# Six pieces of a weight on GpSimd's queue, idle products around the conditioner, and a last store in halves

## The chip, the cores and the metric

One Trainium2 chip. The kernel runs on all 8 NeuronCores, each with its own share of the batch (16 of 128 sequences) and its own copy of the weights; the cores do not talk to each other. The metric is the device time of the slowest core in microseconds. A profiled execution gives a span for each core, from its first to its last instruction, and the time of the execution, which is a little longer.

## The reference

`x` is (128, 64, 256): 128 sequences of 64 tokens; `cond` is (128, 256). Two layers follow each other.

```python
# layer 0: a rank-8 mixer whose factors come from the condition
h = gelu(layernorm(cond) @ W1 + b1)
a1, b1_, a2, b2_ = split(h @ W2 + b2, 4)        # each (B, 256, 8) a sequence
y = gelu((x . a1) . b1_)
x = (y . a2) . b2_ + x
# layer 1: a transformer block with FiLM
h = rmsnorm(x) * (1 + scale1(cond)) + shift1(cond)
x = x + softmax(Q(h) K(h)^T / 16) V(h) @ proj + bias
h = rmsnorm(x) * (1 + scale2(cond)) + shift2(cond)
x = x + gelu(h @ mlp_w1 + b) @ mlp_w2 + b
```

All is float32. The four factors `a1`, `b1_`, `a2`, `b2_` are called factors 0 to 3 below; `W2` (256 by 8192, 8 MB) is the conditioner's second weight.

## The kernel before, in words

**Transfers.** All loads and stores are issued by SyncE (`sp`), on one queue. `W2` comes in 16 pieces of 512 KB, named (m, k, odd): factor m (0 to 3), half k of the contraction (0 or 1), and even or odd ranks. A piece is 128 rows of 4 KB and has its own semaphore. SyncE's order is: `cond` (16 KB), piece (0,0,0), the head (306 KB: first weight, bias columns, the transposed condition), the bias rows `b2` (32 KB), the other three pieces of factor 0, `x_t` (1 MB), the twelve pieces of factors 1 to 3, the first FiLM weight, `qk`, `v_t_proj`; then a wait for factor 0 (`factor_mm`), because `mlp_w1` lands where its pieces lay; then `mlp_w1`, the second FiLM weight, `mlp_w2`. At the end come four stores of 256 KB, each when VectorE has finished it (`out_done`).

**GpSimd** (`pool`) sets constants at the start (identity, selectors, epsilon columns, `hid` and the matrix of ones `ones_f`), then waits for the last factor, clears `pt_sb`, and multiplies the FiLM gains.

**TensorE's list** around the change: two transposes of the normalized condition (L826), the hidden products (L843), the opening of factors 0 and 1 with their bias rows (`factor_open`, L836), a tiny constant product (L1062), and then the factors. `factor(m, k, odd)` (L891) waits for its piece and adds four products of 32 columns into the factor's PSUM tile; each float32 product is two instructions in the trace, so a piece shows as x8. Between the factors stand the mixer's steps, in this order: `a_transpose(0)`, `to_rank(0)` (L917, the first reader of `x_t`), factor 1, `order_b(0)` (L926), (2,0,0), `from_rank(0)` (L934), the rest of factor 2, (3,0,0), `a_transpose(1)` (L904), (3,0,1), `to_rank(1)`, (3,1,0), (3,1,1), `order_b(1)`, `film_products(0)` (L947), `from_rank(1)`, then weight products, norms and `film_products(1)`, which needs the second FiLM weight; the attention of four chunks of 256 tokens and the MLP follow. ScalarE evacuates each factor (L436) and does the four `mixer_gelu` (L444) between `from_rank(0)` and `to_rank(1)`; it evacuates factor 2 after them. `keep_busy(n)` (L1054) issues n products of the ones with themselves into a PSUM tile that nobody reads; it stands in a few places ahead of factor 3's later pieces and of the MLP.

Of the kernel before, what the change touches and what calls it, by code (L numbers as in the profile page):

```python
# [27 lines left out]
P = 128  # L28
# [25 lines left out]
def build_program(nc):  # L54
# [17 lines left out]
    with ctx:  # L72
# [3 lines left out]
        def sem(name):  # L76
            return ctx.enter_context(nc.semaphore(name))
# [4 lines left out]
        def w2c_sb(m):  # L82
            return stream[:, m, :].rearrange("p (k o g d) -> p k o g d", k=KT, o=2, g=R // 2)
# [142 lines left out]
        out_stored = sem("out_stored")  # L226

        memset_done = sem("memset_done")
        ident_made = sem("ident_made")
        sel_made = sem("sel_made")  # L230
        order_made = sem("order_made")
# [111 lines left out]
        @block.sync  # L343
        def _(sp):
            sp.dma_start(cond_sb[:, :], cond_d).then_inc(cond_in, 16)
            for m in range(4):
                for k in range(KT):
                    for odd in range(2):
                        sp.dma_start(w2c_sb(m)[:, k, odd], w2c_d[m, k, odd]).then_inc(w2c_in[m][k][odd], 16)  # L349
                        if (m, k, odd) == (0, 0, 0):  # L350
                            sp.dma_start(head_sb[:, :], rows_d).then_inc(head_in, 16)
                            sp.dma_start(b2_sb[:, :, :], b2_d).then_inc(b2_in, 16)
                if m == 0:
                    sp.dma_start(x_t[:, :, :, :], x_d).then_inc(x_in, 16)
            sp.dma_start(film_raw[0][:, :, :], film_d[0]).then_inc(film_in[0], 16)
            sp.dma_start(qk_sb[:, :, :, :], qk_d).then_inc(qk_in, 16)
            sp.dma_start(vp_in_sb[:, :, :, :], vp_d).then_inc(vp_in, 16)
            sp.wait_ge(factor_mm, 1)
            sp.dma_start(w1_raw, w1_d).then_inc(w1_in, 16)
            sp.dma_start(film_raw[1][:, :, :], film_d[1]).then_inc(film_in[1], 16)  # L360
            sp.dma_start(w2_raw, w2_d).then_inc(w2_in, 16)
            for p in range(NP):
                for d in range(KT):
                    sp.wait_ge(out_done, KT * p + d + 1)
                    sp.dma_start(out_d[p, d], out_sb[p][d]).then_inc(out_stored, 16)
            sp.wait_ge(out_stored, 16 * NP * KT)

        @block.gpsimd
        def _(pool):  # L370
            pool.memset(ident[:, :], 0.0).then_inc(memset_done, 1)
            pool.memset(sel[:, :], 0.0).then_inc(memset_done, 1)
            pool.memset(chunk_order[:, :], 0.0).then_inc(memset_done, 1)
            pool.memset(eps_ln[:, :], 1e-5).then_inc(memset_done, 1)
            pool.memset(eps_rms[:, :], 1e-6).then_inc(memset_done, 1)
            pool.wait_ge(memset_done, 5)
            pool.affine_select(out=ident[:, :], in_=ident[:, :], compare_op=ALU.not_equal, fill=1.0, base=0,
                               pattern=[[-1, P]], channel_multiplier=1).then_inc(ident_made, 1)

            pool.affine_select(out=sel[:, :], in_=sel[:, :], compare_op=ALU.not_equal, fill=1.0, base=0,  # L380
                               pattern=[[-1, R], [0, B]], channel_multiplier=1).then_inc(sel_made, 1)
            pool.affine_select(out=chunk_order[:, :].rearrange("p (c r b) -> p c r b", c=NCH, r=R),
                               in_=chunk_order[:, :].rearrange("p (c r b) -> p c r b", c=NCH, r=R),
                               compare_op=ALU.not_equal, fill=1.0, base=0, pattern=[[-NB, NCH], [-B, R], [-1, NB]],
                               channel_multiplier=1).then_inc(order_made, 1)
            pool.memset(hid[:, :, :, :], 0.0).then_inc(memset_done, 1)
            pool.memset(ones_f[:, :], 1.0).then_inc(memset_done, 1)

            def gain(f, c):

                if f == 0:
                    pool.wait_ge(x1_done, c + 1)
                else:
                    pool.wait_ge(x2_done, KT * (c + 1))
                pool.wait_ge(film_done[f], 2 * KT)
                to = (h1, h2)[f][c]
                pool.tensor_tensor(per_seq(to), per_seq(x1[c]), of_film(f, 0, c), ALU.mult).then_inc(gain_done[f], 1)  # L397

            pool.wait_ge(factor_mm, 4)
            for c in range(NCH):  # L400
                pool.memset(pt_sb[c][:, :, :], 0.0).then_inc(pt_cleared, 1)
            for f in range(2):
                for c in range(NCH):
                    gain(f, c)
# [3 lines left out]
        def _(act):  # L408
# [91 lines left out]
            def gelu_tile(n):  # L500
                p, j = MLP[n]
                act.wait_ge(u_mm, n + 1)
                if p == 0:
                    if n >= UR:
                        act.wait_ge(d_mm, n - UR + 1)
                    act.activation(gelu_hi[:, n % UR, :], u_slot[n % UR][:, :], ACT.Gelu,
                                   bias=cols["mlp_b1"][:, j:j + 1]).then_inc(gelu_hi_done, 1)
                if n >= UR:
                    act.wait_ge(gelu_lo_done, n - UR + 1)
                act.activation(gelu_f[:, n % UR, :], u_slot[n % UR][:, :], ACT.Gelu,  # L510
                               bias=cols["mlp_b1"][:, j:j + 1]).then_inc(gelu_done, 1)
# [72 lines left out]
            gelu_tile(13)  # L584
            gelu_tile(14)
            gelu_tile(15)

        @block.vector
        def _(dve):  # L590
# [12 lines left out]
                                  cols["ln_b"][:, k:k + 1], ALU.mult, ALU.add).then_inc(ln_done, 1)  # L603
            dve.wait_ge(ident_made, 1)
            dve.tensor_reduce(own_c[:, :], ident[:, :].rearrange("p (r b) -> p b r", b=NB), AX.X, ALU.add).then_inc(own_made, 1)
            dve.wait_ge(memset_done, 7)
            for k in range(KT):
                dve.tensor_scalar(qb_rep[:, k, :], ones_f[:, :], cols["q_b"][:, k:k + 1], None, ALU.mult).then_inc(derived, 1)
                for n, b in enumerate(("q_b", "k_b", "v_b")):
# [205 lines left out]
        def _(pe):  # L815
# [4 lines left out]
                return pe.matmul(outp, w_hi, r_lo, start=False, stop=stop)  # L820

            pe.wait_ge(ident_made, 1)
            pe.wait_ge(cond_step, 3)
            for k in range(KT):
# [3 lines left out]
            def factor_open(m):  # L829

                if m < 2:
                    pe.wait_ge(sel_made, 1)
                    pe.wait_ge(b2_in, 16)
                else:
                    pe.wait_ge(factor_out, m - 1)
                pe.matmul(factor_ps[m], sel[:, :], b2_sb[:, m, :], start=True, stop=False)  # L836

            pe.wait_ge(ln_done, KT)
            pe.wait_ge(head_in, 16)  # L840
            for j in range(KT):
                for k in range(KT):
# [205 lines left out]
                last.then_inc(d_mm, 1)  # L1048

            def keep_busy(n):

                for _ in range(n):
                    pe.matmul(ps_q[0][:, 0:P], ones_f[:, :], ones_f[:, :], start=True, stop=True)  # L1054

            factor_open(0)
            factor_open(1)
            pe.wait_ge(hid_done, 2 * KT)
# [17 lines left out]
            factor(2, 0, 1)  # L1076
            factor(2, 1, 0)
            factor_open(3)
            factor(2, 1, 1)
            factor(3, 0, 0)  # L1080
            a_transpose(1)
            pe.wait_ge(const_done, 1)
            keep_busy(2)
            factor(3, 0, 1)
            to_rank(1)
# [126 lines left out]
```

## Time and profile before

| | |
|---|---|
| three runs | 124.51, 125.19, 138.61 us; median 125.19 |
| profiled execution | 124.07 us |
| its spans | 120.0 to 122.3 us; slowest core 7 |
| TensorE busy on core 7 | 108.5 us, 89% of the span |
| VectorE, ScalarE, GpSimd busy | 59.5, 58.4, 13.2 us |
| moved by transfers | 15.15 MB, mean 124 GB/s over the span |

A busy share is of the whole span; the transfers fall almost wholly into the first 45 us. In the rows further down a timeline row begins with the start and the duration in us and ends, in brackets, with the idle time of the engine before it and what ended that. The granted clock of TensorE is given as a share of its full speed.

### The profile page before, as it was taken

The numbers are of one execution on the slowest core, as the hardware profiler recorded it, in microseconds if no ns is written. First come the engines' busy times: TensorE is split into PE (matmuls) and PEld (weight loads), VectorE is DVE, ScalarE is ACT, GpSimd is POOL, SyncE is SP. The second block draws the span as 40 slices with busy tenths as digits, with TensorE's granted clock in tenths as the row PEclk, the third lists the DMA queues.
The fourth block names the chain that finished last, engine by engine and source line by source line (L and its number), as shares of the span: only waits on it lengthen the run. The fifth ranks groups of instructions, "written<-read, shape, count | busy, mean of one in ns | idle before, by whom it ended". The sixth has DMA issues, their size and how long they took to land.

```text
span 122.3 us, 1896 instructions; the slowest of 8 cores (120.0 to 122.3 us)
## 1 busy us (share of the span) xinstructions
PE 108.5 (89%) x708; PEld 79.2 (65%) x708; DVE 59.5 (49%) x132; ACT 58.4 (48%) x124; POOL 13.2 (11%) x26
## 2 busy tenths in 40 slices
PE   0159969996999999999997999999999999999990
PEld 0057423341546768877786888788888888888860
DVE  1170011000111999758389999293486648262521
ACT  4502010037302789965658769694999044412000
POOL 7000000000003393000016003040000000000000
PEclk9999999999679999889999999999999999999999
DMA  2899999999999980000000000000000040000004
GB/s 84 225 280 322 301 339 331 330 339 352 350 324 350 339 301 21 5 5 0 0 0 0 5 0 0 0 0 0 0 0 0 5 172 0 0 0 0 3 0 172
DMA packets 4088, 15.15 MB, mean 124 GB/s; under 512 B 472, under 2 KB 488, under 8 KB 3696
## 3 DMA queue, kind: packets, MB, share of 16 engines
q1 hardware_dynamic: 4080, 15.04, 37.4%
q8 instruction: 5, 0.08, 0.2%
q14 instruction: 3, 0.02, 0.1%
HBM read 13.99 MB, written 1.05 MB: 123 GB/s over the span
## 4 chain that ended last, share of the span: by engine, by line
PE 70%; DMA 16%; SPq 8%; DVE 3%; issue 1%
DMA stream<-cond_w 16%; SPq L349 6%; PE ps_q L990 6%; PE ps_c L974 6%; PE ps_q L818 6%; PE ps_q L820 6%; PE ps_q L819 6%; PE ps_c L818 6%; PE ps_c L819 6%; PE ps_c L820 6%; PE ps_q L852 3%; PE ps_c L1015 2%; PE ps_c L962 2%; PE ps_q L1054 2%; PE ps_q L891 2%; PE ps_c L1000 2%
## 5 line engine op out<-in xcount | busy, mean ns | idle before, releaser
L510 ACT ACTIVATE x_sb<-ps_q,head_sb 128x512 f32<-128x512 f32 x16 | 11.0, 689 | 11.4 <-PE ps_q L820 11.4
L725 DVE TENSOR_TENSOR gelu_lo<-x_sb,gelu_hi 128x512 fp32r<-128x512 f32 x16 | 11.6, 724 | 7.1 <-ACT x_sb L510 6.1
L397 POOL TENSOR_TENSOR stream<-stream,film_sb 128x512 f32<-128x512 f32 x8 | 10.0, 1265 | 34.5 <-DVE stream L715 30.6
L891 PE MATMUL ps_q<-stream,hid 128*32 128x256 f32 x128 | 12.8, 528 | 1.0 <-DMA stream<-cond_w 1.0
L818 PE MATMUL ps_q<-h_hi,w_hi 128*128 128x512 f32 x32 | 13.0, 405 | 0.0
L820 PE MATMUL ps_q<-h_lo,w_hi 128*128 128x512 f32 x32 | 12.5, 391 | 0.0
L819 PE MATMUL ps_q<-h_hi,w_lo 128*128 128x512 f32 x32 | 12.5, 390 | 0.0
L820 PE MATMUL ps_c<-gelu_lo,w_hi 128*128 128x512 f32 x32 | 12.4, 389 | 0.0
L818 PE MATMUL ps_c<-gelu_hi,w_hi 128*128 128x512 f32 x32 | 12.4, 389 | 0.0
L819 PE MATMUL ps_c<-gelu_hi,w_lo 128*128 128x512 f32 x32 | 12.4, 389 | 0.0
L891 PEld LDWEIGHTS ps_q<-stream,hid 128*32 128x32 f32 x128 | 4.3, 143 | 7.3 <-issue 4.5
L630 DVE COPY a_sb<-ps_c 128x256 f32<-128x256 f32 x2 | 0.8, 424 | 16.2 <-PE ps_c L904 16.2
L990 PE MATMUL ps_q<-vp_sb,stream 128*128 128x257 f32 x32 | 8.2, 399 | 0.0
L974 PE MATMUL ps_c<-stream,g_sb 128*128 128x256 f32 x32 | 8.2, 400 | 0.0
L674 DVE TENSOR_TENSOR stream<-stream,film_sb 128x512 f32<-128x512 f32 x8 | 7.0, 873 | 0.3
L436 ACT ACTIVATE b_rows<-ps_q 128x256 f32<-128x256 f32 x2 | 0.8, 383 | 13.1 <-PE ps_q L891 13.1
L974 PEld LDWEIGHTS ps_c<-stream,g_sb 128*128 128x128 f32 x32 | 6.2, 197 | 1.1 <-issue 0.2
L820 PEld LDWEIGHTS ps_q<-h_lo,w_hi 128*128 128x128 f32 x32 | 6.0, 188 | 1.3
L722 DVE CAST gelu_hi<-x_sb 128x512 fp32r<-128x512 f32 x8 | 3.4, 428 | 7.1 <-PE ps_c L820 5.1
L820 PEld LDWEIGHTS ps_c<-gelu_lo,w_hi 128*128 128x128 f32 x32 | 6.0, 188 | 1.3
L818 PEld LDWEIGHTS ps_c<-gelu_hi,w_hi 128*128 128x128 f32 x32 | 6.0, 188 | 1.3
L819 PEld LDWEIGHTS ps_c<-gelu_hi,w_lo 128*128 128x128 f32 x32 | 6.0, 188 | 1.2
(128 smaller groups left out, 182.6 us busy)
## 6 DMA issues: line engine op xcount, KB each, us to landing
stream<-cond_w SPq DMA_DIRECT2D x16, 512.0 KB, 16.0
stream<-mlp_w SPq DMA_DIRECT2D x2, 1024.0 KB, 21.0
x_sb<-x_t SPq DMA_DIRECT2D x1, 1024.0 KB, 12.5
film_raw<-film SPq DMA_DIRECT2D x2, 512.0 KB, 19.1
out_t<-gz SPq DMA_DIRECT2D x4, 256.0 KB, 2.1
qk_sb<-qk_t SPq DMA_DIRECT2D x1, 512.0 KB, 19.0
vp_in_sb<-v_t_proj SPq DMA_DIRECT2D x1, 512.0 KB, 19.1
head_sb<-cond_head SPq DMA_DIRECT2D x1, 306.0 KB, 5.3
```

The source lines that it names most:

```text
L349: sp.dma_start(w2c_sb(m)[:, k, odd], w2c_d[m, k, odd]).then_inc(w2c_in[m][k][odd], 16)
L397: pool.tensor_tensor(per_seq(to), per_seq(x1[c]), of_film(f, 0, c), ALU.mult).then_inc(gain_done[f], 1)
L510: act.activation(gelu_f[:, n % UR, :], u_slot[n % UR][:, :], ACT.Gelu, bias=cols["mlp_b1"][:, j:j + 1]).then_inc(gelu_done, 1)
L674: dve.tensor_tensor(per_seq(h), per_seq(h), of_film(n, 1, c), ALU.add).then_inc(h_done[n], 1)
L725: dve.tensor_tensor(gelu_lo[:, n % UR, :], gelu_f[:, n % UR, :], f32(gelu_hi[:, n % UR, :]), ALU.subtract).then_inc(gelu_lo_done, 1)
L818: pe.matmul(outp, w_hi, r_hi, start=start, stop=False)
L819: pe.matmul(outp, w_lo, r_hi, start=False, stop=False)
L820: return pe.matmul(outp, w_hi, r_lo, start=False, stop=stop)
L852: last = pe.matmul(half(ps, d), lhs[:, j, d * P:(d + 1) * P], rhs[:, j, :], start=(j == 0), stop=(j == KT - 1))
L891: last = pe.matmul(factor_ps[m][32 * g:32 * g + 32, :], hid[:, k, odd, :], w2c_sb(m)[:, k, odd, g, :], start=False, stop=ends)
L974: last = pe.matmul(half(ps_c[c], e), g_sb[:, k, e * P:(e + 1) * P], h1[c][:, k, :], start=(k == 0), stop=(k == KT - 1))
L990: last = pe.matmul(v_ps[c][j], h1[c][:, k, j * P:(j + 1) * P], vp_sb[:, k, :], start=(k == 0), stop=(k == KT - 1))
```

## The change

1. The odd pieces of factors 1 to 3, six of 512 KB, are issued by GpSimd on its own queue, after its constants. SyncE keeps the even pieces and all of factor 0; its order is otherwise the same.
2. `ones_f` is set first on GpSimd, with a semaphore of its own. TensorE issues six idle products before the conditioner's transposes, six before the hidden products, and two more before and two behind (2,1,1); the wait for `const_done` moves ahead of them, since the idle products overwrite the tile that holds the constant.
3. The last of the four stores is split by rows: SyncE stores rows 0 to 63, ScalarE rows 64 to 127.

```diff
         def _(sp):
...
-                    for odd in range(2):
-                        sp.dma_start(w2c_sb(m)[:, k, odd], w2c_d[m, k, odd]).then_inc(w2c_in[m][k][odd], 16)
-                        if (m, k, odd) == (0, 0, 0):
-                            sp.dma_start(head_sb[:, :], rows_d).then_inc(head_in, 16)
-                            sp.dma_start(b2_sb[:, :, :], b2_d).then_inc(b2_in, 16)
+                    sp.dma_start(w2c_sb(m)[:, k, 0], w2c_d[m, k, 0]).then_inc(w2c_in[m][k][0], 16)
+                    if m == 0:
+                        sp.dma_start(w2c_sb(m)[:, k, 1], w2c_d[m, k, 1]).then_inc(w2c_in[m][k][1], 16)
+                    if (m, k) == (0, 0):
+                        sp.dma_start(head_sb[:, :], rows_d).then_inc(head_in, 16)
+                        sp.dma_start(b2_sb[:, :, :], b2_d).then_inc(b2_in, 16)
...
-                    sp.dma_start(out_d[p, d], out_sb[p][d]).then_inc(out_stored, 16)
-            sp.wait_ge(out_stored, 16 * NP * KT)
+                    rows = slice(0, P // 2) if (p, d) == (NP - 1, KT - 1) else slice(0, P)
+                    sp.dma_start(out_d[p, d, rows], out_sb[p][d][rows]).then_inc(out_stored, 16)
+            sp.wait_ge(out_stored, 16 * (NP * KT + 1))
...
         def _(pool):
+            pool.memset(ones_f[:, :], 1.0).then_inc(ones_made, 1)
             pool.memset(ident[:, :], 0.0).then_inc(memset_done, 1)
...
             pool.memset(hid[:, :, :, :], 0.0).then_inc(memset_done, 1)
-            pool.memset(ones_f[:, :], 1.0).then_inc(memset_done, 1)
+            for m in range(1, 4):
+                for k in range(KT):
+                    pool.dma_start(w2c_sb(m)[:, k, 1], w2c_d[m, k, 1]).then_inc(w2c_in[m][k][1], 16)
...
             gelu_tile(15)
+            act.wait_ge(out_done, NP * KT)
+            act.dma_start(out_d[NP - 1, KT - 1, P // 2:], out_sb[NP - 1][KT - 1][P // 2:]).then_inc(out_stored, 16)
...
-            dve.wait_ge(memset_done, 7)
+            dve.wait_ge(ones_made, 1)
...
+            pe.wait_ge(ones_made, 1)
+            keep_busy(6)
             pe.wait_ge(ident_made, 1)
             pe.wait_ge(cond_step, 3)
...
             pe.wait_ge(ln_done, KT)
+            keep_busy(6)
             pe.wait_ge(head_in, 16)
...
             factor_open(3)
+            pe.wait_ge(const_done, 1)
+            keep_busy(2)
             factor(2, 1, 1)
+            keep_busy(2)
             factor(3, 0, 0)
             a_transpose(1)
-            pe.wait_ge(const_done, 1)
             keep_busy(2)
```

## Rows read from the trace of the kernel before

**Rows 1.** The list of cores: span and mean granted clock.

```profile
core 7: 122.3 us, clock 0.979
```

**Rows 2.** The chain of waits, core 7: start, length, what.

```profile
11.08 19.45 DMA stream<-cond_w
...
118.39 1.43 DVE gz L734 x2
```

**Rows 3.** Windows, core 7: length, engines' busy times, granted clock, DMA share, GB/s.

```profile
0.00:4.00 4.00, 0.00 (x0) 0.00 (x0) 0.80 (x3) 2.01 (x4) 2.15 (x14) 1.00 0.45 147
4.00:16.50 12.50, 8.88 (x51) 5.64 (x52) 2.53 (x15) 2.20 (x6) 0.00 (x0) 1.00 0.97 282
...
16.50:25.80 9.30, 8.28 (x62) 3.11 (x62) 0.85 (x2) 0.70 (x2) 0.00 (x0) 1.00 1.00 332
25.80:35.00 9.20, 8.16 (x89) 3.90 (x88) 0.42 (x1) 3.80 (x7) 0.00 (x0) 0.81 1.01 347
33.00:36.00 3.00, 3.00 (x32) 1.48 (x24) 0.42 (x1) 0.00 (x0) 0.00 (x0) 0.68 1.02 328
```

**Rows 4.** The timeline of core 7: TensorE's and ScalarE's steps that are named.

```profile
12.24 3.64 PE L891 MATMUL ps_q<-stream,hid 128*32 128x256 f32 x32
...
17.59 1.94 PE L917 MATMUL ps_c<-x_sb,a_sb 128*32 128x256 f32 x16 [0.52 <-DVE a_sb L630]
...
20.61 3.64 PE L891 MATMUL ps_q<-stream,hid 128*32 128x256 f32 x32
...
27.16 2.07 ACT L444 ACTIVATE gz<-ps_c 128x512 f32<-128x512 f32 x4 [1.29 <-PE ps_c L934]
...
30.00 0.38 ACT L436 ACTIVATE a_rows<-ps_q 128x256 f32<-128x256 f32 x1 [0.77 <-PE ps_q L891]
...
31.15 0.44 PE L904 MATMUL ps_c<-chunk_order,a_rows 128*128 128x128 f32 x2
...
31.42 0.95 PE L1054 MATMUL ps_q<-ones_f 128*128 128x128 f32 x4
...
33.16 1.92 PE L917 MATMUL ps_c<-gz,a_sb 128*32 128x256 f32 x16
...
45.91 0.64 PE L947 MATMUL ps_c<-film_raw,head_sb 128*32 128x128 f32 x16
```

**Rows 5.** The second FiLM weight: its issue (timeline, core 7), and its landing (line L360).

```profile
24.78 1.55 SPq L360 DMA_DIRECT2D film_raw<-film  x1
...
DMA to landing us min/median/max: 19.5/19.5/19.5
```

**Rows 6.** SyncE's issues, core 7: start and length of issuing.

```profile
3.99 0.44 SPq L354 DMA_DIRECT2D x_sb<-x_t  x1
4.47 13.38 SPq L349 DMA_DIRECT2D stream<-cond_w  x12
```

**Rows 7.** The page's part on DMA issues: KB each, median us from issue to landing.

```profile
x_sb<-x_t SPq DMA_DIRECT2D x1, 1024.0 KB, 12.5
...
out_t<-gz SPq DMA_DIRECT2D x4, 256.0 KB, 2.1
...
cond_sb<-cond_head SPq DMA_DIRECT2D x1, 16.0 KB, 1.7
```

**Rows 8.** The timeline of GpSimd, core 7: its first constant, and its work after the constants.

```profile
0.73 0.20 POOL L371 MEMSET ident<- 128x128 f32 x1 [0.29 <-POOLq L1204]
...
36.82 1.07 POOL L401 MEMSET stream<- 128x256 f32 x4 [33.90 <-PE ps_q L891]
```

**Rows 9.** The timeline of core 0: the same two steps of the mixer.

```profile
31.61 0.44 PE L904 MATMUL ps_c<-chunk_order,a_rows 128*128 128x128 f32 x2
...
32.88 1.05 PE L917 MATMUL ps_c<-gz,a_sb 128*32 128x256 f32 x16
```

**Rows 10.** The timeline of TensorE, core 7: its first two steps.

```profile
4.33 0.36 PE L826 MATMUL ps_q<-ident,cond_n 16*128 16x16 f32 x2 [4.33 <-DVE cond_n L597]
7.48 1.89 PE L843 MATMUL ps_q<-ln_t,head_sb 128*128 128x16 f32 x8 [2.78 <-DVE ln_t L602]
```

More of the change, by code:

```diff
@@ L228, in build_program @@
         memset_done = sem("memset_done")
+        ones_made = sem("ones_made")
         ident_made = sem("ident_made")
@@ L820, in three, with keep_busy @@
                 return pe.matmul(outp, w_hi, r_lo, start=False, stop=stop)
+            def keep_busy(n):
+                for _ in range(n):
+                    pe.matmul(ps_q[0][:, 0:P], ones_f[:, :], ones_f[:, :], start=True, stop=True)
+            pe.wait_ge(ones_made, 1)
+            keep_busy(6)
             pe.wait_ge(ident_made, 1)
@@ L1048, in down @@
                 last.then_inc(d_mm, 1)
-            def keep_busy(n):
-                for _ in range(n):
-                    pe.matmul(ps_q[0][:, 0:P], ones_f[:, :], ones_f[:, :], start=True, stop=True)
             factor_open(0)
```

## The prediction, on record before the result

> **What bounds the kernel now.** Read the list of cores first: the slowest is core 7, and its span is the one to predict [rows 1]. Then the chain of waits: from 11.08 us it sits 19.45 us on the pieces of the conditioner's second weight, then runs through TensorE and ends with VectorE's last additions at 118.39 us [rows 2]. The windows say why: from 4 us on the DMA share is 0.97 to 1.01 and the rate 282, then 332 to 347 GB/s [rows 3]. So the first 45 us are bound by bytes, the rest by TensorE. The hinge is `film_products(1)`, at 45.91 us on core 7 [rows 4], though its weight had landed at 24.78 + 19.5 = 44.3 us [rows 5]: core 7 is 1.6 us behind the transfers there. What makes that product later makes the end later by as much.
>
> Inside the byte-bound part the order of landing matters. SyncE sends one queue: `x_t` is issued at 3.99 us, behind the four pieces of factor 0, and the twelve pieces of factors 1 to 3 follow it [rows 6]. `x_t` takes 12.5 us to land [rows 7], so 16.5 us, just ahead of its first reader `to_rank(0)`.
>
> **The pieces on GpSimd's queue.** No byte goes away. 6 × 512 KB = 3.15 MB leave SyncE's queue and stand in a second one. GpSimd stands idle for 33.90 us before 36.82 us, so from 2.92 us on [rows 8]; six issues cost it nothing even at 5 us each, and what is queued behind them waits for factor 3. SyncE saves six issues of 13.38/12 = 1.1 us each [rows 6], worth nothing: the DMA share beside them is full [rows 3].
>
> The Trainium skill, "DMA: Bandwidth & Descriptors", section "Issuing engines are not separate DMA queues", says that issuing from several engines saves only the issuing time, as all transfers share the same 16 engines; by it alone the end would stay where it is, at about 124.6 us, which is rival 4 below.
>
> What the move does change is who is beside `x_t`. Through `x_t`, SyncE's queue holds 16 + 4 × 512 + 306 + 32 + 1024 = 3426 KB = 3.51 MB. By the windows 4 × 0.147 + 12.5 × 0.282 = 4.11 MB are in at 16.5 us, so a landing stands 0.6 MB behind the count. After the change GpSimd's pieces flow from about 4 us (2.92 us, and about 1 us for the issue, an estimate; SyncE's first transfer took 1.7 us from issue to landing [rows 7]). No row shows two loaded queues; the share lies between none and all. With half, the 2.92 MB that SyncE still owes at 4 us (3.51 − 0.59) bring 2.92 MB of GpSimd's along, and `x_t` lands at a count of 3.51 + 2.92 + 0.6 = 7.03 MB: 16.5 + 2.92/0.332 = 25.3 us. With all, GpSimd's whole 3.15 MB come first: 26.0 us. With a third, 1.46 MB come along: 20.9 us. From half upward the answer hardly moves, so I take 25.5 us, 9 us later than now. The same skill page ("Queues, rings and completion order") has each DMA engine take its rings in turn, a packet from each; by that the share is near half and the sum the same.
>
> From there: the odd pieces are in, the even ones come alone at 0.524/0.347 = 1.5 us each [rows 3], plus 0.3 us for what is left of GpSimd's. (1,1,0) lands at 28.8, (3,0,0) at 33.4, (3,1,0) at 35 us, where all bytes are as far as before. Factor 1 ends 0.9 us after its third piece (two pieces; 32 products of four pieces take 3.64 us at the slow pace, row at 20.61 us, so 0.91 each, half at the fast one): 29.7 us. Now it ends at 20.61 + 3.64 = 24.25, and the four `mixer_gelu` end at 27.16 + 2.07 = 29.23, 4.98 us later, through `order_b(0)` and `from_rank(0)` [rows 4]. So the gelus end at 34.7 us. Only then ScalarE evacuates factor 2 (0.38 us, as at 30.00 us), and `a_transpose(1)` to `to_rank(1)` takes 33.16 − 31.15 = 2.0 us on core 7 [rows 4], 32.88 − 31.61 = 1.3 us on core 0 [rows 9]: `to_rank(1)` starts at 36.4 to 37.1 us instead of 33.16. From there core 7 needs 45.91 − 33.16 = 12.75 us to the hinge, without a wait for a transfer but with a slow `to_rank(1)` (1.92 us; core 0 1.05): 11.6 us at the fast pace. The hinge comes at 48.0 to 49.9 us: **+2.1 to +4.0, I take +3.0**, the middle, as cores stand at either pace in these rows.
>
> **The idle products.** The same 16 products took 1.92 us on core 7 where the granted clock was 0.68, and 1.05 us on core 0 [rows 3, 4, 9]: the lower level, 1.2 GHz, against 2.4. Core 7 had waited on pieces before it [rows 2]. The first six stand before the conditioner's transposes, which wait until 4.33 us [rows 10]; a pair (four instructions) takes 0.95 us at the slow pace (row at 31.42 us [rows 4]), so six take at most 2.85 us from about 0.95 us, when GpSimd's first memset ends (0.73 + 0.20 [rows 8]): done at 3.8, cost 0; were that cover gone, 2.85. The second six stand in front of the hidden products (now at 7.48 us [rows 10]) and move them, and factor 0 (now at 12.24 us [rows 4]), by 1.4 (fast pace) to 2.85 us. They cost 0 too: (0,1,1) now lands at a count of 2.46 + 1.87 + 0.6 = 4.93 MB, 19.0 us, and `to_rank(0)` waits for `x_t` till 25.5. Without these covers the price is up to 2.85, less what the later waits give back. Two more pairs stand before and behind (2,1,1): 1.0 to 1.9 us, beside the gelus, 0; bare, those 1.9. The wait on `const_done`, now ahead of them, is for a step whose products run before factor 0: 0. What they can give is at most the 1.6 us that core 7 is behind its transfers, and not where TensorE first waits 6 us for `x_t`: I take 0.
>
> SyncE's wait for factor 0 ahead of `mlp_w1` is met at about 19.6 us; some 5 MB are then still queued, so the queues don't run dry: 0. The early memset of the ones, and its own semaphore: 0.20 us on GpSimd, beside work that waits for the head, 0.
>
> **The last store.** The stores take 2.1 us from issue to landing, the 16 KB load 1.7 [rows 7]. Half on each queue can save that difference, 0.4, or lose as much if a first transfer on ScalarE's queue starts slowly; I take −0.2, as the halved transfer is nearer to the small one.
>
> **Sum.** The profiled execution took 124.07 us (span 122.3, 1.8 around it): 124.07 + 3.0 − 0.2 = 126.9. It is 0.4 under the lowest of the runs shown; the median, 125.19, is of three that hold a 138.61. The mean of 124.07, 124.51 and 125.19 is 124.6, so I forecast **127.4 us**, its own range 126 to 130. A measurement here tells 2%, 2.5 us, from no change.
>
> **The rivals.**
> 1. Not slower, one mechanism: GpSimd's queue gets about a third. For it: its start is later than SyncE's, and no row excludes it; against it: nothing in the profile makes one queue weaker. `x_t` lands at 20.9, even pieces every 2.3 us, (1,1,0) at 25.5, gelus end at 31.4, (3,0,0) at 32.5, `to_rank(1)` 34.3 to 35.0, the hinge at 45.9 to 47.8: 0 to +1.9, 124.4 to 126.5 us. It decides if `x_t` is in by 21 us.
> 2. Faster: two queues fill the engines better while the rate is still 282 GB/s [rows 3]. At 332 the 12.5 us bring 0.62 MB more, 1.9 us for every later landing, and core 7, kept warm, gives up to its 1.6: 121.0 to 124.4. Against it: the share is 0.97 there already.
> 3. GpSimd's pieces starve, at a fifth: (3,1,1) would land after 45 us and the end pass 130 us. Against it: the two queues hold the same 4 KB rows.
> 4. Nothing shows: the bytes are the same, their order is hidden, and the idle products do not lift the clock: 124.6 − 0.2 = 124.4 us. Against it: only the 1.6 us between landing and hinge [rows 4, 5] could hide 9 us of `x_t`.
>
> **Chances.** Forecast 0.52, rival 1 0.20, rival 2 0.13, rival 3 0.10, rival 4 0.05. Slower by over 2% (past 127.1): 0.6 of the forecast and rival 3, 0.42. Faster: 0.08 of rival 2. The rest, 0.50, is within 2%. The range 122.8 to 129.8 leaves out rival 3 and the lower part of rival 2.
>
> **What would show it.** Landing of `x_t` near 25 us and `to_rank(0)` starting there instead of at 17.59 [rows 4]; odd pieces of all factors in by 27; `to_rank(1)` at 36 to 37, `film_products(1)` at 48 to 50 with no wait for a transfer; from there to the end the same 72.5 us. If `x_t` lands by 21, the share was mis-sized; if the rate before 16.5 us is above 320 GB/s, rival 2; if factor 0 rather than `x_t` is late, the second six products cost after all.

## The result, and the profile after

The changed kernel takes **132.72 us** (median of four runs, 131.24 to 134.21) against 124.85 us for the kernel before. The ratio is **1.0556, with a 95% interval of 1.0443 to 1.0668**: slower by about 5.6%. The forecast was 127.4 us with a range up to 129.8; the direction was right, the size was not.

One point comes first. The section on the change says that SyncE's order is otherwise the same. The diff shows that it is not: the head and the bias rows stand behind (0,0,1) now, one piece later. An experiment below asks what that alone is worth.

In the profiled execution the cores of one die ran slower than the other's (medians 129.5 and 128.2 us), so it is read on core 7, which is on the other die and is the core of [rows 1 to 8]. The list of cores, span and mean granted clock:

```profile
core 4: 127.2 us, clock 0.993
core 7: 130.0 us, clock 0.921
```

The chain of waits of core 7 answers [rows 2]:

```profile
6.51 22.22 DMA stream<-cond_w
...
125.37 1.43 DVE gz L742 x2
```

The pieces of the weight still carry the first part of it, and now until 28.73 us instead of 30.53; what is new is that TensorE starts behind them with almost the whole mixer still to do. The DMA issues of core 7, with KB each and us from issue to landing, answer [rows 7]:

```profile
stream<-cond_w POOLq DMA_DIRECT2D x6, 512.0 KB, 18.9
x_sb<-x_t SPq DMA_DIRECT2D x1, 1024.0 KB, 17.1
film_raw<-film SPq DMA_DIRECT2D x2, 512.0 KB, 26.0
out_t<-gz SPq DMA_DIRECT2D x3, 256.0 KB, 2.1
head_sb<-cond_head SPq DMA_DIRECT2D x1, 306.0 KB, 8.2
out_t<-gz SPq DMA_DIRECT2D x1, 128.0 KB, 2.4
out_t<-gz ACTq DMA_DIRECT2D x1, 128.0 KB, 2.7
```

The row of GpSimd's six issues (L393), core 7:

```profile
DMA to landing us min/median/max: 10.5/18.9/26.0
```

`x_t` takes 17.1 us where it took 12.5. Each half of the last store takes longer (2.4 and 2.7 us) than a whole store (2.1). The timeline of core 7 answers [rows 4]; the lines of the file have moved, so L907 is `factor`, L933 `to_rank`, L942 `order_b`, L950 `from_rank`, L834 `keep_busy`, L963 `film_products`, and ACT L450 `mixer_gelu`:

```profile
2.88 3.40 POOL L393 DMA_DIRECT2D stream<-cond_w  x6
4.69 0.66 SPq L356 DMA_DIRECT2D x_sb<-x_t  x1
...
10.88 2.93 PE L834 MATMUL ps_q<-ones_f 128*128 128x128 f32 x12 [5.77 <-DVE ln_t L610]
...
21.97 1.94 PE L933 MATMUL ps_c<-x_sb,a_sb 128*32 128x256 f32 x16 [1.93 <-DMA x_sb<-x_t]
...
25.48 1.93 PE L907 MATMUL ps_q<-stream,hid 128*32 128x256 f32 x16 [0.42 <-DMA stream<-cond_w]
28.78 1.94 PE L907 MATMUL ps_q<-stream,hid 128*32 128x256 f32 x16 [1.37 <-DMA stream<-cond_w]
31.22 1.22 PE L942 MATMUL ps_c<-b_rows,chunk_order 128*128 128x256 f32 x2 [0.50 <-ACT b_rows L442]
...
33.38 2.09 PE L950 MATMUL ps_c<-y_sb,b_sb 32*128 32x256 f32 x16
...
35.54 2.07 ACT L450 ACTIVATE gz<-ps_c 128x512 f32<-128x512 f32 x4 [2.68 <-PE ps_c L950]
38.17 0.71 PE L834 MATMUL ps_q<-ones_f 128*128 128x128 f32 x4
39.38 0.71 PE L834 MATMUL ps_q<-ones_f 128*128 128x128 f32 x4
...
41.86 1.05 PE L933 MATMUL ps_c<-gz,a_sb 128*32 128x256 f32 x16
...
53.73 0.64 PE L963 MATMUL ps_c<-film_raw,head_sb 128*32 128x128 f32 x16
```

Read it by its brackets. `to_rank(0)` waits 1.93 us for `x_t`, and factor 1 waits twice for its pieces, the second time until 28.78 us; before, factor 1 was through at 24.25. The last piece of factor 1 is what is late.

The other cores differ in the first of these waits. On the seven others `to_rank(0)` waits not for `x_t` but for `a_sb`, which comes from factor 0; it starts there 0.5 to 1.8 us after `x_t` has landed. All but core 4 then wait 0.4 to 2.8 us for the second half of factor 1, as core 7 does. Core 4 is the one that factor 0 holds up most; `x_t` had landed there at 21.5 us:

```profile
23.32 1.94 PE L933 MATMUL ps_c<-x_sb,a_sb 128*32 128x256 f32 x16 [0.52 <-DVE a_sb L638]
...
26.34 3.71 PE L907 MATMUL ps_q<-stream,hid 128*32 128x256 f32 x32
```

The windows of core 7 (length, busy times, granted clock, DMA share, GB/s) answer [rows 3]:

```profile
4.00:16.50 12.50, 5.98 (x34) 5.39 (x38) 2.72 (x15) 2.22 (x6) 2.28 (x5) 1.00 1.00 276
16.50:25.80 9.30, 6.46 (x56) 2.49 (x52) 0.88 (x3) 0.38 (x1) 0.00 (x0) 0.55 0.99 339
25.80:35.00 9.20, 7.33 (x58) 2.92 (x50) 0.00 (x0) 0.77 (x2) 0.00 (x0) 0.50 0.98 315
```

The rate is no higher than before: the three stretches together give 306 GB/s, where [rows 3] give 316. The granted clock is 0.55 and 0.50 in the stretch in which factors 1 and 2 are worked on, that is the lower level. Two further windows of core 7 say when it fell:

```profile
14.00:17.40 3.40, 3.40 (x39) 2.50 (x38) 0.16 (x1) 0.77 (x4) 0.00 (x0) 1.00 0.99 311
17.40:37.90 20.50, 15.79 (x112) 5.99 (x104) 0.85 (x2) 3.21 (x7) 0.00 (x0) 0.50 0.99 330
```

It fell while TensorE was still at factor 0 (16.27 to 18.87 us), so before the waits for `x_t` and for factor 1, and it rose again at 37.9 us, after TensorE had worked without a wait since 31.2 us.

### The profile page after: what moved, and what is told of

Read it like the earlier page. It is cut to its first block, busy times and chain, and to the rows that moved or that the text cites. A ratio compares the mean times of both kernels' runs of the same rounds, so it can differ in the third digit from the quotient of the medians.

```text
span 131.6 us, 1960 instructions; the slowest of 8 cores (126.0 to 131.6 us)
## 1 busy us (share of the span) xinstructions
PE 115.9 (88%) x740; PEld 85.6 (65%) x740; DVE 59.5 (45%) x132; ACT 58.4 (44%) x124; POOL 16.5 (13%) x32
## 3 DMA queue, kind: packets, MB, share of 16 engines
q1 hardware_dynamic: 3152, 11.77, 28.1%
## 4 chain that ended last, share of the span: by engine, by line
PE 70%; DMA 19%; SPq 4%; DVE 3%; issue 1%
DMA stream<-cond_w 19%; PE ps_q L826 6%; PE ps_q L1006 6%; PE ps_q L828 6%; PE ps_q L827 6%; PE ps_c L990 6%; PE ps_c L828 5%; PE ps_c L827 5%; PE ps_c L826 5%; PE ps_q L907 5%; PE ps_q L834 4%; PE ps_q L868 3%; PE ps_c L950 2%; PE ps_c L1031 2%; PE ps_c L978 2%; SPq L349 2%
## 5 line engine op out<-in xcount | busy, mean ns | idle before, releaser
L834 PE MATMUL ps_q<-ones_f 128*128 128x128 f32 x48 | 11.1, 392 | 6.6 <-DVE ln_t L610 5.6
L907 PE MATMUL ps_q<-stream,hid 128*32 128x256 f32 x128 | 14.2, 573 | 2.1 <-DMA stream<-cond_w 2.1
L834 PEld LDWEIGHTS ps_q<-ones_f 128*128 128x128 f32 x48 | 9.2, 282 | 9.0 <-DVE ln_t L610 5.7
L733 DVE TENSOR_TENSOR gelu_lo<-x_sb,gelu_hi 128x512 fp32r<-128x512 f32 x16 | 11.6, 724 | 7.0 <-ACT x_sb L516 6.1
L403 POOL TENSOR_TENSOR stream<-stream,film_sb 128x512 f32<-128x512 f32 x8 | 10.0, 1264 | 33.7 <-DVE stream L723 29.8
L828 PE MATMUL ps_q<-h_lo,w_hi 128*128 128x512 f32 x32 | 12.5, 391 | 0.0
L827 PE MATMUL ps_q<-h_hi,w_lo 128*128 128x512 f32 x32 | 12.5, 390 | 0.0
L907 PEld LDWEIGHTS ps_q<-stream,hid 128*32 128x32 f32 x128 | 4.3, 148 | 8.4 <-DMA stream<-cond_w 4.1
L826 PEld LDWEIGHTS ps_q<-h_hi,w_hi 128*128 128x128 f32 x32 | 6.0, 188 | 1.2
## 6 DMA issues: line engine op xcount, KB each, us to landing
stream<-cond_w SPq DMA_DIRECT2D x10, 512.0 KB, 21.3
stream<-mlp_w SPq DMA_DIRECT2D x2, 1024.0 KB, 22.5
```

The source lines that it names most:

```text
L733: dve.tensor_tensor(gelu_lo[:, n % UR, :], gelu_f[:, n % UR, :], f32(gelu_hi[:, n % UR, :]), ALU.subtract).then_inc(gelu_lo_done, 1)
L826: pe.matmul(outp, w_hi, r_hi, start=start, stop=False)
L827: pe.matmul(outp, w_lo, r_hi, start=False, stop=False)
L907: last = pe.matmul(factor_ps[m][32 * g:32 * g + 32, :], hid[:, k, odd, :], w2c_sb(m)[:, k, odd, g, :], start=False, stop=ends)
```

## Experiments

Theory: the second queue moves no byte faster; it puts bytes that are needed late (factors 2 and 3) ahead of bytes that are needed early (`x_t`, factor 1). Rivals: the idle products in the way, the later head, something in GpSimd's way of issuing, or a second loaded queue as such. Unless an edit says otherwise it is made in the kernel before; ratios are to the kernel before.

To compare them in one place, this table has the start of four steps, as means over the eight cores, worked out from the timelines of each kernel's profiled execution. The last column counts the cores on which `from_rank(0)` took over 1.5 us (1.15 at the higher level, 2.09 at the lower). "Changed" is the changed kernel in a second execution.

| kernel | `to_rank(0)` | `order_b(0)` | `to_rank(1)` | `film_products(1)` | cores at the lower level | ratio |
|---|---|---|---|---|---|---|
| before | 17.8 | 24.4 | 32.5 | 45.2 | 3 | 1 |
| e2 idle alone | 18.7 | 24.9 | 33.1 | 45.5 | 1 | 1.0006 |
| e3 head alone | 19.9 | 24.2 | 32.7 | 45.2 | 0 | 0.9984 |
| e5 factor 1 odd | 20.2 | 27.1 | 34.6 | 46.9 | 2 | none |
| e6 factor 3 odd | 19.9 | 27.4 | 37.2 | 49.4 | 4 | 1.0238 |
| e1 GpSimd alone | 21.8 | 30.0 | 38.4 | 50.3 | 6 | 1.0451 |
| e7 ScalarE's queue | 21.7 | 30.3 | 38.5 | 50.4 | 7 | 1.0346 |
| e8 e1, kept busy | 22.5 | 31.0 | 38.0 | 49.8 | 1 | 1.0311 |
| e13 one queue, order | 21.0 | 28.1 | 36.2 | 48.1 | 4 | 1.0241 |
| e15 one queue, later | 21.3 | 29.8 | 38.7 | 50.6 | 7 | 1.0523 |
| e14 GpSimd, paced | 19.9 | 26.9 | 35.0 | 46.9 | 0 | 1.0220 |
| e9 changed, no second six | 21.1 | 29.7 | 39.4 | 51.3 | 7 | 1.0562 |
| e10 changed, head back | 21.8 | 30.3 | 39.6 | 51.5 | 7 | 1.0499 |
| e12 changed, no idle | 21.3 | 29.7 | 39.0 | 50.9 | 7 | 1.0496 |
| e11 changed | 21.9 | 29.2 | 39.5 | 51.4 | 7 | 1.0548 |

What is late at `film_products(1)` is late at the end. The mean span grows by 4.7 us in e1 (121.14 to 125.86) where the step moved by 5.1, and by 6.5 in e11 where it moved by 6.2. The intervals of e6, e13 and e14, given below, lie above 1 but reach under 1.02: these kernels are slower, by an amount that is not told from 2%.

### The four parts, each alone

**e1**, the six pieces on GpSimd's queue and nothing else:

```diff
-                    for odd in range(2):
+                    for odd in range(1 if m else 2):
...
+            for m in range(1, 4):
+                for k in range(KT):
+                    pool.dma_start(w2c_sb(m)[:, k, 1], w2c_d[m, k, 1]).then_inc(w2c_in[m][k][1], 16)
```

> Only the six odd pieces go to GpSimd's queue; the head stays directly behind piece (0,0,0) as before, no new idle products, one whole last store. Theory A (the second queue takes share from x_t and from the even pieces, and this is most of the loss): x_t lands at 21 to 23 us, the hinge film_products(1) at 47 to 50 us, 128 to 130 us in all. Theory B (the loss is the conditioner, by the later head and the idle products): at most 1.5 us over before, 126 us or less.

Measured: 130.04 us, ratio 1.0451 (1.0362 to 1.0541). This part alone carries most or all of the loss. Its timeline on core 2 (here L920 is `to_rank`, L894 `factor`, L929 `order_b`, L937 `from_rank`, L950 `film_products`):

```profile
21.26 1.93 PE L920 MATMUL ps_c<-x_sb,a_sb 128*32 128x256 f32 x16 [3.49 <-DMA x_sb<-x_t]
24.27 1.94 PE L894 MATMUL ps_q<-stream,hid 128*32 128x256 f32 x16
27.02 1.93 PE L894 MATMUL ps_q<-stream,hid 128*32 128x256 f32 x16 [0.82 <-DMA stream<-cond_w]
29.46 1.22 PE L929 MATMUL ps_c<-b_rows,chunk_order 128*128 128x256 f32 x2 [0.50 <-ACT b_rows L439]
...
31.62 2.09 PE L937 MATMUL ps_c<-y_sb,b_sb 32*128 32x256 f32 x16
...
50.12 0.65 PE L950 MATMUL ps_c<-film_raw,head_sb 128*32 128x128 f32 x16
```

The signs of the changed kernel are all here, without its idle products and its later head: the wait for `x_t`, the wait for factor 1's second half, and then steps at the lower level.

**e2**, the idle products alone (six, six, two and two, with the early ones and their semaphore):

```diff
+            pool.memset(ones_f[:, :], 1.0).then_inc(ones_made, 1)
...
+            pe.wait_ge(ones_made, 1)
+            keep_busy(6)
...
             pe.wait_ge(ln_done, KT)
+            keep_busy(6)
...
+            pe.wait_ge(const_done, 1)
+            keep_busy(2)
             factor(2, 1, 1)
+            keep_busy(2)
```

> Only the idle products (six, six, two and two) and the early ones are added; one load queue in the order of before, whole last store. Theory A: factor 0 ends 2.7 us later, but the transfers still bound factors 2 and 3, so 124 to 126 us. Theory B: the 2.7 us and the two pairs are on the path: 127 us or more. A third view, that they lift TensorE's clock: under 124 us.

Measured: 125.09 us, ratio 1.0006 (0.9941 to 1.0071).

**e3**, only the head and the bias rows one piece later:

```diff
-                        if (m, k, odd) == (0, 0, 0):
+                        if (m, k, odd) == (0, 0, 1):
```

> Only the head and b2 are issued one piece later (behind (0,0,1)), as the changed kernel also does; all else as before. The head lands 1.5 to 2 us later. Theory A: hidden by the wait for the pieces of factor 2, 124 to 125.5 us. Theory B: the whole shift reaches the end, 126 us or more.

Measured: 123.90 us, ratio 0.9984 (0.9941 to 1.0027). The table has the lesson: `to_rank(0)` starts 2.1 us later than before and `order_b(0)` no later. Two microseconds at `to_rank(0)` are free as long as factor 1's pieces are in time.

**e4**, only the last store in halves:

```diff
-                    sp.dma_start(out_d[p, d], out_sb[p][d]).then_inc(out_stored, 16)
+                    rows = slice(0, P // 2) if (p, d) == (NP - 1, KT - 1) else slice(0, P)
+                    sp.dma_start(out_d[p, d, rows], out_sb[p][d][rows]).then_inc(out_stored, 16)
...
+            act.wait_ge(out_done, NP * KT)
+            act.dma_start(out_d[NP - 1, KT - 1, P // 2:], out_sb[NP - 1][KT - 1][P // 2:]).then_inc(out_stored, 16)
```

> Only the last store is in halves, on SyncE's and ScalarE's queue. Both theories: within 0.4 us of before, either sign; the prediction took -0.2.

Measured: 124.95 us, ratio 1.0046 (0.9995 to 1.0097). No gain; if anything a loss.

### Which pieces, and whose queue

**e5** moves only factor 1's two odd pieces to GpSimd's queue, **e6** only factor 3's. The bytes beside `x_t` are the same in both.

```diff
+                        if odd and m == 1:
+                            continue
...
+            for k in range(KT):
+                pool.dma_start(w2c_sb(1)[:, k, 1], w2c_d[1, k, 1]).then_inc(w2c_in[1][k][1], 16)
```

(e6 has 3 in place of 1.)

> Only the two odd pieces of factor 1, (1,0,1) and (1,1,1), go to GpSimd's queue; the other fourteen stay on SyncE's in the order of before. Theory A (what counts is how many bytes that are not yet needed land ahead of x_t and of factor 1's last piece): x_t comes up to 3 us later, but factor 1 is complete at the same count of 5.6 MB as before, so 124 to 126 us. Theory C (a second queue costs in itself, by GpSimd's issuing or by the sharing): a third of the six pieces' loss or more, 126 to 127 us.

> Only the two odd pieces of factor 3, (3,0,1) and (3,1,1), go to GpSimd's queue, the same 1.05 MB as in the run with factor 1's. Theory A: they are needed last and land ahead of x_t and of factors 1 and 2; all of these come up to 1.05/0.33 = 3.2 us later, 126 to 128 us. Theory C: the same as the run with factor 1's pieces, within 0.7 us.

Measured: e5 125.89 us (124.45 to 127.36) beside 124.59 for before, about 1% more, with no interval; e6 128.69 us, ratio 1.0238 (1.0128 to 1.0347). `to_rank(0)` and `order_b(0)` are equally late in both, within 0.3 us. The difference is made afterwards: in e5 nothing more comes late, in e6 the pieces of factors 2 and 3 that stayed on SyncE's queue are behind factor 3's odd ones. The timeline of core 2 of e6 (L895 is `factor`) shows one wait behind the other:

```profile
30.00 0.64 PE L895 MATMUL ps_q<-stream,hid 128*32 128x256 f32 x8 [0.20 <-DMA stream<-cond_w]
31.32 0.64 PE L895 MATMUL ps_q<-stream,hid 128*32 128x256 f32 x8 [0.69 <-DMA stream<-cond_w]
...
34.55 0.64 PE L895 MATMUL ps_q<-stream,hid 128*32 128x256 f32 x8 [1.06 <-DMA stream<-cond_w]
```

So the same number of bytes on the second queue costs more when they are needed later. The amount was more than expected: e6 lies above the 126 to 128 us of theory A.

**e7** issues all six from ScalarE, behind its second activation, instead of GpSimd:

```diff
...
+            for m in range(1, 4):
+                for k in range(KT):
+                    act.dma_start(w2c_sb(m)[:, k, 1], w2c_d[m, k, 1]).then_inc(w2c_in[m][k][1], 16)
```

> All six odd pieces on a second queue as in the first run of this study, but issued by ScalarE (behind its second activation, at about 4 us) and not by GpSimd. Theory A: any second queue lets them past; x_t at 20 us or later, 128 to 132 us. Theory C in the form that GpSimd's own path is slow: 126 us or less.

Measured: 129.79 us, ratio 1.0346 (1.0245 to 1.0446). The table's row is that of e1 within 0.3 us at every step. It is not GpSimd's way of issuing.

### The order with one queue, the second queue with another order

Every kernel that lost so far had both a second queue and another order of landing. **e13** has one queue, SyncE's, with the 16 pieces and `x_t` put into about the order in which they had landed in e1:

```diff
...
+            for m, k, odd in ((0, 0, 1), (0, 1, 0), (1, 0, 1), (0, 1, 1), (1, 1, 1), (2, 0, 1)):
+                piece_in(m, k, odd)
+            sp.dma_start(x_t[:, :, :, :], x_d).then_inc(x_in, 16)
+            for m, k, odd in ((1, 0, 0), (2, 1, 1), (1, 1, 0), (3, 0, 1), (2, 0, 0), (3, 1, 1), (2, 1, 0), (3, 0, 0), (3, 1, 0)):
+                piece_in(m, k, odd)
```

> One queue, SyncE's, as in the kernel before, but its 16 pieces and x_t put into about the order in which they landed with the second queue: (1,0,1), (1,1,1) and (2,0,1) ahead of x_t, (2,1,1), (3,0,1) and (3,1,1) between the even pieces. Order theory (what costs is that bytes land ahead of their need, whoever issues them): x_t lands near 21 to 22 us, factor 1 ends at 28 to 30 us, film_products(1) at 48.5 to 51.5 us, 128.5 to 131 us in all. Rival (a second loaded queue costs by itself, through its packets or its issuing): with one queue the loss goes away, 124 to 126 us.

Measured: 127.66 us, ratio 1.0241 (1.0150 to 1.0333), between what theory and rival said. On core 2 (L919 `to_rank`, L893 `factor`, L928 `order_b`, L936 `from_rank`):

```profile
20.89 1.71 PE L919 MATMUL ps_c<-x_sb,a_sb 128*32 128x256 f32 x16 [2.92 <-DMA x_sb<-x_t]
23.68 3.64 PE L893 MATMUL ps_q<-stream,hid 128*32 128x256 f32 x32
27.82 0.77 PE L928 MATMUL ps_c<-b_rows,chunk_order 128*128 128x256 f32 x2 [0.50 <-ACT b_rows L438]
...
30.11 1.15 PE L936 MATMUL ps_c<-y_sb,b_sb 32*128 32x256 f32 x16
```

`x_t` is nearly as late as in e1 (21.0 against 21.8 us at `to_rank(0)`), but factor 1 runs through in one piece: (1,1,0) had landed earlier than in e1. The order had not been copied well. **e15** mends that by two exchanges, (3,0,1) ahead of (1,1,0) and (3,1,1) ahead of (2,0,0):

```diff
-            for m, k, odd in ((1, 0, 0), (2, 1, 1), (1, 1, 0), (3, 0, 1), (2, 0, 0), (3, 1, 1), (2, 1, 0), (3, 0, 0), (3, 1, 0)):
+            for m, k, odd in ((1, 0, 0), (2, 1, 1), (3, 0, 1), (1, 1, 0), (3, 1, 1), (2, 0, 0), (2, 1, 0), (3, 0, 0), (3, 1, 0)):
```

> As e13_one_queue_order (one queue), with one exchange: (3,0,1) stands ahead of (1,1,0), and (3,1,1) ahead of (2,0,0), since in e13 factor 1's last piece landed 1.5 to 2 us earlier than with the second queue alone. Order theory: factor 1's second half now waits about 1 to 1.5 us for (1,1,0), order_b(0) moves from 28 to 29.5 us, film_products(1) to 49.5 to 50.5 us and the loss from 2.4% to 3.6 to 4.8%. Rival (the rest of the loss belongs to a second loaded queue as such): the loss stays at 2 to 3%.

Measured: 130.91 us, ratio 1.0523 (1.0358 to 1.0687). Core 2, same lines as e13:

```profile
21.16 1.94 PE L919 MATMUL ps_c<-x_sb,a_sb 128*32 128x256 f32 x16 [3.18 <-DMA x_sb<-x_t]
...
24.17 1.94 PE L893 MATMUL ps_q<-stream,hid 128*32 128x256 f32 x16
27.32 1.94 PE L893 MATMUL ps_q<-stream,hid 128*32 128x256 f32 x16 [1.22 <-DMA stream<-cond_w]
29.77 1.22 PE L928 MATMUL ps_c<-b_rows,chunk_order 128*128 128x256 f32 x2 [0.50 <-ACT b_rows L438]
...
32.26 2.09 PE L936 MATMUL ps_c<-y_sb,b_sb 32*128 32x256 f32 x16
```

Step for step this is e1, within 0.4 us up to `order_b(0)` on core 2 and within 0.6 us in every mean of the table, with all transfers on one queue; it is a little more than the 3.6 to 4.8% expected. **The order in which the bytes land is enough to make the whole loss of the second queue.** Going from e13 to e15, two exchanges of 512 KB moved `film_products(1)` by 2.5 us.

**e14** is the reverse: six pieces on GpSimd's queue, but factor 2's are issued when (0,1,1) has landed and factor 3's when `x_t` has.

```diff
...
+            for k in range(KT):
+                pool.dma_start(w2c_sb(1)[:, k, 1], w2c_d[1, k, 1]).then_inc(w2c_in[1][k][1], 16)
+            pool.wait_ge(w2c_in[0][1][1], 16)
+            for k in range(KT):
+                pool.dma_start(w2c_sb(2)[:, k, 1], w2c_d[2, k, 1]).then_inc(w2c_in[2][k][1], 16)
+            pool.wait_ge(x_in, 16)
+            for k in range(KT):
+                pool.dma_start(w2c_sb(3)[:, k, 1], w2c_d[3, k, 1]).then_inc(w2c_in[3][k][1], 16)
```

> Six odd pieces on GpSimd's queue as in the changed kernel, all else as before, but GpSimd issues factor 1's two at once, factor 2's when (0,1,1) has landed and factor 3's when x_t has landed, so that less of what is needed late stands beside x_t and factor 1. Order theory: x_t still 2 to 4 us late as with factor 1's pieces alone, factor 1 and factor 2 little late, 125 to 127.5 us. Rival (a second loaded queue costs by itself): all six pieces go through it still, so 128.5 to 131 us.

Measured: 126.53 us, ratio 1.0220 (1.0116 to 1.0325): half of the loss is gone with the same six pieces on the same queue. The timeline of core 7 (L392 and L395 are GpSimd's later issues, L925 `to_rank`, L934 `order_b`):

```profile
15.61 1.04 POOL L392 DMA_DIRECT2D stream<-cond_w  x2 [11.40 <-DMA stream<-cond_w]
...
19.54 1.94 PE L925 MATMUL ps_c<-x_sb,a_sb 128*32 128x256 f32 x16 [1.89 <-DMA x_sb<-x_t]
19.68 1.05 POOL L395 DMA_DIRECT2D stream<-cond_w  x2 [3.03 <-DMA x_sb<-x_t]
...
26.69 0.91 PE L934 MATMUL ps_c<-b_rows,chunk_order 128*128 128x256 f32 x2 [0.50 <-ACT b_rows L444]
```

Factor 1's two pieces still stand beside `x_t`, and what is left is about what they alone cost in e5 (46.9 us at `film_products(1)` in both). That two queues share a need-order without any loss was not tried.

### The lower level, and the other parts inside the changed kernel

**e8** is e1 with idle products where TensorE waits, eight before `to_rank(0)` and two behind each half of factor 1:

```diff
+            pe.wait_ge(const_done, 1)
+            keep_busy(8)
             to_rank(0)
...
+                keep_busy(2)
```

> The first run of this study (six pieces on GpSimd's queue, nothing else) with eight idle products ahead of to_rank(0), where TensorE waits about 3 us for x_t, and two behind each half of factor 1. If the lower clock after that wait is part of the loss, the way from x_t's landing to film_products(1), 29 us there, falls to 26 or 27 us: 127 to 128.5 us. If it is the transfers alone: within 0.7 us of 130.0.

Measured: 129.01 us, ratio 1.0311 (1.0204 to 1.0417). On core 1 (L1057 `keep_busy`, L920 `to_rank`, L894 `factor`, L937 `from_rank`):

```profile
19.55 1.95 PE L1057 MATMUL ps_q<-ones_f 128*128 128x128 f32 x16
22.51 1.07 PE L920 MATMUL ps_c<-x_sb,a_sb 128*32 128x256 f32 x16 [1.01 <-DMA x_sb<-x_t]
...
28.92 1.07 PE L894 MATMUL ps_q<-stream,hid 128*32 128x256 f32 x16 [1.78 <-DMA stream<-cond_w]
...
32.45 1.15 PE L937 MATMUL ps_c<-y_sb,b_sb 32*128 32x256 f32 x16
```

`to_rank(0)` and factor 1 run at the higher level, 1.07 us where e1 has 1.93, but TensorE still waits for the pieces (1.78 us). One core in eight has `from_rank(0)` at the lower level instead of six, and `film_products(1)` comes at 49.8 instead of 50.3 us. The last piece of factor 1 landed 1.4 us later in e8 than in e1, in the mean of the cores (28.9 against 27.5 us), and `order_b(0)` came 1.0 us later; from there to `film_products(1)` e8 takes 18.8 us where e1 takes 20.3. So the lower level looks like a part of the loss, with about 1.5 of the 5.1 us on this stretch the smaller one. In time the 1.4% between e1 and e8 is not told from nothing, as their intervals overlap, and 129.01 us lies between the two expectations.

**e9**, **e10** and **e12** take one part out of the changed kernel, **e11** is the changed kernel itself:

```diff
             pe.wait_ge(ln_done, KT)
-            keep_busy(6)
             pe.wait_ge(head_in, 16)
```

(e9, against the changed kernel)

```diff
+                    for odd in range(1 if m else 2):
...
-                    if (m, k) == (0, 0):
...
+                        if (m, k, odd) == (0, 0, 0):
```

(e10, with the odd piece of factor 0 behind the head)

```diff
-            pe.wait_ge(ones_made, 1)
-            keep_busy(6)
...
-            keep_busy(6)
...
-            keep_busy(2)
             factor(2, 1, 1)
-            keep_busy(2)
```

(e12)

> The changed kernel without the second six idle products, those ahead of the hidden products. Theory D (x_t is late anyway, so what delays factor 0 is hidden): factor 0 ends 2.7 us earlier, TensorE waits for x_t instead, at most 0.8 us less than the changed kernel in this call. Theory E (with the later head and the six, factor 0 and not x_t opens the chain, and the loss on top of the queue's is theirs): 1.5 us less or more.

> The changed kernel with the head and b2 again directly behind piece (0,0,0). The head lands about 2 us earlier. Theory D: at most 0.8 us less than the changed kernel in this call. Theory E: 1.5 us less or more.

> The changed kernel itself, so that the three others of this call stand beside it on the same chip: 131 to 133 us.

> The changed kernel without any of the new idle products (both sixes and the two pairs around (2,1,1)); queue, head and store as changed. Theory D: what the changed kernel loses beyond the second queue is the pairs, which TensorE runs at the lower clock behind the wait for x_t: 129.5 to 130.5 us, as the queue alone. Theory E: also 129.5 to 130.5, and then without the second six alone the same. If the idle products cost nothing: as the changed kernel, 131 us or more.

Measured: 1.0562 (1.0473 to 1.0651), 1.0499 (1.0389 to 1.0608), 1.0548 (1.0427 to 1.0669) and 1.0496 (1.0380 to 1.0612), with medians of 131.03, 131.81, 131.26 and 131.18 us. None of the parts gives back anything that can be measured. What they add to the queue's own 4.5% is about a per cent by the middle values (5.56% against 4.51%), with intervals that overlap, so it stays open. None of these kernels is faster than the one before.

## Why the prediction missed

**What held.** The mechanism, the direction and the place: bytes of a second queue ahead of `x_t` and factor 1, seen as a wait of TensorE and then as a later `film_products(1)`, with no wait for a transfer there. [rows 2] ends 72.5 us behind the hinge; the changed kernel's chain ends 125.37 − 53.73 = 71.6 us behind its own. That two queues would fill the engines better (rival 2) is false: 276 GB/s against 282 in the same stretch [rows 3]. The Trainium skill, "DMA: Bandwidth & Descriptors", "Issuing engines are not separate DMA queues", says that several issuing engines save only issuing time; the rates agree, but the time did not stay, because the interleaving that the same section speaks of changes the order.

**The share, and `x_t`.** Forecast 25.5 us by a share of half from about 4 us on; on core 7 it landed at 4.69 + 17.1 = 21.8, near the 21 that was to speak for rival 1. GpSimd's first piece landed at 2.88 + 10.5 = 13.4 us by the row of its issues, whose landings run from 10.5 to 26.0 us after issue. With the last issue at 5.7 us, the other five pieces came in 18.3 us, 0.143 MB a us. So by 21.8 us about 0.524 + 8.4 × 0.143 = 1.7 MB of GpSimd's had come, not the 2.92 of the sum: 1.2 MB less, 3.6 us at 0.332, and 25.3 − 3.6 = 21.7. That is a third of what had moved since 4 us (1.7 of 0.276 × 12.5 + 0.339 × 5.3 = 5.25), as rival 1 had it.

The step that failed here is the start more than the share. The transfer records of the trace have the first packet of GpSimd's queue at 7.80 us on core 7 (7.1 to 8.8 us on the eight cores), 4.9 us after its first issue; from there until `x_t` landed it moved 0.42 of the bytes. The Trainium skill, "DMA: Bandwidth & Descriptors", "Queues, rings and completion order", has each engine take the rings that it has work for in turn, packet by packet; the 0.42 is near the half that this gives.

**The even pieces.** The sum let them come alone after `x_t`, 1.5 us each, as all but a rest of GpSimd's would be in. They were not (the last came at 31.7 us), and they shared on: (1,0,0) and (1,1,0) took from 21.8 to 28.73 us, 6.9 us for the two. That (1,1,0) came when it was forecast, at 28.8 us, is luck: the two misses cancel. Rival 1 had the share and missed here, with 25.5 us.

**What follows factor 1**, the term that made the number wrong. The sum took `order_b(0)` to the end of the gelus, and then `to_rank(1)`, from rows at the higher level and with nothing new in TensorE's list. Against it core 7 shows:
- the end of factor 1, 28.78 + 1.94 = 30.72 instead of 29.7, as both of the second half's pieces run at the lower level (the sum took the fast pace, though the row that it cites, 3.64 us, is at the slow one): +1.0;
- from there to the end of the gelus (37.61) 6.89 us instead of 4.98, with `order_b(0)` 1.22 for 0.70, a piece 1.08 for 0.64, `from_rank(0)` 2.09 for 1.15: +1.9;
- from the gelus to `to_rank(1)` 41.86 − 37.61 = 4.25 us instead of 1.3 to 2.0 and the 0.38 of ScalarE, 2.05 in the middle: +2.2. The two pairs of idle products stand in that list ahead of `a_transpose(1)`; each delays the next step by 0.64 us, 1.28 together. They had been put at nothing, "beside the gelus", and the trace has them behind the gelus, at 38.17 and 39.38 us; the rest is factor 2, begun late and at the lower level.
- from `to_rank(1)` to the hinge 11.87 us, where the forecast's middle had 12.2: −0.3. (The sum's 11.6 us at the fast pace is a slip: 12.75 less the 0.87 us that the slow `to_rank(1)` costs is 11.9.)

The sum, 1.0 + 1.9 + 2.2 − 0.3 = +4.8, takes the forecast's 48.95 us to 53.75, and the trace has 53.73. On core 4 of the same execution, factor 1 still ran at the lower pace (3.71 us), and from `order_b(0)` on (0.70 us) all steps ran at the higher; it reached the hinge at 51.02, with the two pairs on its path too, and a wait of 0.93 us for (2,0,0). So the bound of 49.9 us was too low for two reasons: the pairs stood at nothing, and the lower level had been priced from `to_rank(1)` on, not from the second half of factor 1 on, where TensorE was still at it.

**The idle products.** Costed at nothing, and alone they are nothing (e2). Inside the changed kernel the second pairs are on the path. In e12, which lacks them, `order_b(0)` comes 0.5 us later than in e11 and `film_products(1)` 0.5 us earlier: on that stretch 1.0 of the 1.28 us comes back, while the time is the same within its interval. The second six start at 10.88 us, behind `ln_t`, which needs the head (landed at 2.13 + 8.2 = 10.3 us); they move factor 0 to 16.27 us, and on core 7 it is still done (18.87 us) before `x_t` lands, as forecast. On the seven other cores `a_sb`, which follows from it, comes after `x_t`, and there the prediction's own sign that the second six cost after all is met. In e9 and in e10 `to_rank(0)` waits for `x_t` again on all eight cores, and neither gains anything that can be measured. The wait for factor 1's second half, which seven cores of the changed kernel have, fits that: what comes late ahead of it is hidden by it.

**The head.** The section on the change misread this step, and the prediction has no term for it; it costs nothing alone (e3), and nothing that can be measured in the changed kernel (e10).

**The store.** −0.2 us was forecast from the nearness of 128 KB to the 16 KB load of 1.7 us. The halves took 2.4 and 2.7 us; e4 gives no gain.

**The rivals.** Rival 4 said that the order is hidden. e3 shows how far that is true: 2 us at `to_rank(0)`. e15 shows where it stops, at the last piece of factor 1.

## What to carry to other kernels

When loads are bound by bytes, as here, a queue is an order: the second queue did not add rate, it let what is needed last run beside what is needed first. The price can be asked with one queue, by writing the order of landing out by hand, if that order is right in the pieces that close a factor: the first copy (e13) showed 2.4%, the mended one (e15) 5.2%. Look for the piece that closes a factor, not for the first reader that waits: 2 us at the first reader were free, two exchanged pieces of 512 KB cost 2.5 us. Price the steps behind a new wait at the lower clock level, and count idle products that stand in the list ahead of the step that is late.

## What the runs showed of the hardware

- ScalarE's and GpSimd's queues fared alike beside SyncE's: the six pieces' median landing is 18.4 us after issue on either (e7 and e1, slowest core of each).
- A second queue that is issued behind a loaded one began late: the first packet came 4.9 us after the first issue on GpSimd's queue (changed kernel, core 7) and 5.1 us on ScalarE's (e7, core 4). SyncE's first packet, ahead of all other loads, came 1.0 us after its issue.
- The granted clock in the records is not always the pace. In e15, core 2, the windows row of the stretch in which `from_rank(0)` took 2.09 us reads 1.00:

```profile
25.80:35.00 9.20, 7.22 (x54) 2.92 (x54) 0.00 (x0) 1.35 (x4) 0.00 (x0) 1.00 1.00 334
```

  The trace's first record of the clock on that core is at 35.3 us, and a stretch ahead of the first record reads 1.00. Core 4 of the changed kernel is another case: its first record is at 29.9 us and its mean clock reads 0.993, while `to_rank(0)` there took 1.94 us. The duration of a step that is known at both levels (1.15 and 2.09 us here) is the safer witness.
- A store of half the size took longer on either queue (2.4 and 2.7 us against 2.1).
